# A four-layer graph and expert kernel: one vector operation leaves a router loop, and GpSimd's add no longer waits for VectorE

### Which function is being tuned?

```python
x = x + _L0_gnn_ref(_layernorm(x, axis=-1), adj, ...)   # graph convolutions on 5 groups of the first 25 nodes
x = x + _L0_ffn_ref(_layernorm(x, axis=-1), ...)        # 8 experts, each token uses its best 2
x = x + _L1_gnn_ref(_layernorm(x, axis=-1), adj, ...)   # graph convolution on all 128 nodes
x = x + _L1_ffn_ref(_layernorm(x, axis=-1), ...)        # shared MLP and 4 gated experts
```

```python
gate_scores = jnp.einsum('bsd,ed->bse', x, Wg) + bg
topk_scores, topk_idx = jax.lax.top_k(gate_scores, K)   # K = 2, E = 8
topk_probs = jax.nn.softmax(topk_scores, axis=-1)
```

```python
A_hat = A + jnp.eye(N, dtype=A.dtype)
deg = A_hat.sum(axis=-1)
dis = (deg + EPS) ** (-0.5)
```

### What does the change do?

- In the router loop the operation `mb` (and its step, the twelfth of a turn, so `TK` becomes 11) is taken out. A single operation over the whole tile, 128x1024, does the same sum at the start of VectorE's list in the rank stage, ahead of `iota_l`; TensorE waits for it with a new semaphore `mb_ready`. The tile `mb` is allocated in the rank stage and no longer through both.
- GpSimd's `degrees` no longer waits for `nb_ready`.
- `gnb` moves from the end of turn j to the beginning of turn j + 1, with the buffer and the wait count shifted by one.

```diff
@@ router stage
-            TK = 12
+            TK = 11
@@ GpSimd
                     def degrees(i, p):
-                        pool.wait_ge(nb_ready, i + p + 1)
                         pool.wait_ge(an_loaded[p], 8 * i + 16)
                         pool.wait_ge(deg_ready, i + p + 1)
@@ VectorE, body
                         q = 1 - p
                         b = j - 1
+                        if third:
+                            dve.wait_ge(root_done, j - 1)
+                            nc.vector.scalar_tensor_tensor(nb[p][:, :], mv[p][:, :, 0], -1.0, root[p][:, :],
+                                                           ALU.mult, ALU.mult).then_inc(nb_ready, 1)
...
                             step(same(m1, wd, tv[2]))
-                            after(11)
-                            dve.sem_inc(passed, 1)
-                            step(nc.vector.tensor_tensor(mb[:, bass.ds(RG * c, RG), :], m0, m1, ALU.add))
...
-                        if second:
-                            dve.wait_ge(root_done, j)
-                            nc.vector.scalar_tensor_tensor(nb[q][:, :], mv[q][:, :, 0], -1.0, root[q][:, :],
-                                                           ALU.mult, ALU.mult).then_inc(nb_ready, 1)
@@ rank stage, TensorE
+                    pe.wait_ge(mb_ready, 1)
                     for e in range(E0):
                         last = nc.tensor.matmul(p_tot[:, e:e + 1], mb[:, :, e], ones16[:, 0:1], start=True, stop=True)
@@ rank stage, VectorE
+                    nc.vector.tensor_tensor(mb[:, :, :], mask[0][:, :, :], mask[1][:, :, :], ALU.add)\
+                      .then_inc(mb_ready, 1)
                     nc.vector.tensor_copy(iota_l[:, :, :], ...)
```

More of the change, by code:

```diff
@@ L179, in build @@
         mask = [alloc(lgp, f"mask{k}", [P, B, E0]) for k in range(2)]
-        mb = alloc(lgp, "mb", [P, B, E0], F16)
         dif = alloc(lgp, "dif", [P, B])
@@ L774, in build @@
             pm = alloc(ctx, "pm", [P, B])
+            mb = alloc(ctx, "mb", [P, B, E0], F16)
             tot = alloc(ctx, "tot", [P, E0], F16)
@@ L807, in build @@
             exp_done = sem("s_exp_done")
+            mb_ready = sem("s_mb_ready")
             tot_done = sem("s_tot_done")
```

### What did one profiled run look like?

How to read it: one execution, slowest core, us unless ns; L and a number is a source line. 1 busy time by engine, 2 the same in 40 slices (tenths; PEclk the granted TensorE clock), 3 DMA queues, 4 the chain that set the end, 5 groups by cost and what they waited for, 6 DMA issues and landing times. The chain is left out here.

```text
span 1467.8 us, 27293 instructions
## 1 busy us (share of the span) xinstructions
PE 1262.8 (86%) x6384; PEld 887.8 (60%) x6384; DVE 1133.0 (77%) x4047; ACT 980.8 (67%) x1877; POOL 836.8 (57%) x767
## 2 busy tenths in 40 slices
PE   5887599836499999999999993389999999999998
PEld 4666366624277777777777772245655565556565
DVE  5878488899679999999999984477677777767764
ACT  1233255559389999999999992266666767666674
POOL 3454255450277776777777763666666666666610
PEclk9999655568699999999999996599999999999999
DMA  4665365420122233232222272212222222222210
GB/s 161 189 190 164 97 176 170 132 115 1 47 72 75 80 75 76 79 76 80 77 80 75 80 72 59 56 51 61 71 69 57 69 71 60 59 71 70 58 37 23
DMA packets 136900, 124.08 MB, mean 85 GB/s; under 512 B 14654, under 2 KB 116386, under 8 KB 135715
## 3 DMA queue, kind: packets, MB, share of 16 engines
q1 hardware_dynamic: 119459, 88.03, 19.5%
q0 software_dynamic: 17408, 35.69, 11.2%
HBM read 83.89 MB, written 39.77 MB: 84 GB/s over the span
## 5 line engine op out<-in xcount | busy, mean ns | idle before, releaser
L1059 POOL DMA_INDIRECT exg<-xln_scratch,eidx x288 | 325.5, 1130 | 130.0 <-issue 72.1
L1362 POOL DMA_INDIRECT yg<-expert_rows_scratch,idx x256 | 247.3, 966 | 101.1 <-issue 77.8
L1213 DVE TENSOR_TENSOR ehl<-ehr,ehh 128x512 fp32r<-128x512 f32 x288 | 197.4, 685 | 27.8 <-ACT ehh L1084 27.8
L1081 ACT ACTIVATE ehr<-p_eh,bc 128x512 f32<-128x512 f32 x288 | 198.6, 690 | 26.5 <-PE p_eh L1123 18.9
L1084 ACT ACTIVATE ehh<-ehr 128x512 fp32r<-128x512 f32 x288 | 182.1, 632 | 9.1
L1600 DVE SCALAR_TENSOR_TENSOR xtok<-yg,prob,xtok 128x128 f32 (+1 forms) x256 | 80.3, 348 | 126.8 <-DMA yg<-expert_rows_scratch,idx 119.1
L1369 POOL TENSOR_TENSOR root_l<-pre_l,mhalf 128x4 f32<-128x4 f32 x64 | 80.8, 1263 | 134.7 <-DVE pre_l L1620 134.7
L1121 PE MATMUL p_ey<-ehh,wh 128*128 128x512 f32 x288 | 126.8, 440 | 0.9 <-DVE ehl L1213 0.8
L1121 PE MATMUL p_eh<-exh,wh 128*128 128x512 f32 x288 | 125.7, 437 | 1.5 <-DVE exl L1208 1.5
L1461 PE MATMUL p_lh<-x4t,w 128*128 128x512 f32 x256 | 122.2, 601 | 0.0
L1123 PE MATMUL p_eh<-exh,wl 128*128 128x512 f32 x288 | 114.2, 396 | 0.0
(11 more groups left out here) (213 smaller groups left out, 3055.3 us busy)
## 6 DMA issues: line engine op xcount, KB each, us to landing
expert_rows_scratch<-eyo SPq DMA_DIRECT2D x72, 256.0 KB
xtok<-in_x_tok SPq DMA_DIRECT2D x8, 1024.0 KB, 7.1
an<-in_a_t SPq DMA_DIRECT2D x16, 512.0 KB, 4.4
xln_scratch<-xl SPq DMA_DIRECT2D x16, 512.0 KB, 5.1
at<-in_a_t SPq DMA_DIRECT2D x32, 256.0 KB, 2.9
out<-outx SPq DMA_DIRECT2D x32, 256.0 KB, 2.5
wj<-in_w_grp SPq DMA_DIRECT2D x16, 321.0 KB, 4.3
exg<-xln_scratch,eidx POOLq DMA_INDIRECT x288
```

What stands on the lines that cost most here:

```text
L1059: pool.indirect_dma_start(out=xg[p][:, k, :], out_offset=None, in_=xln_d, in_offset=bass.IndirectOffsetOnAxis(ap=idx[p][:, k:k + 1], axis=0))\
L1081: nc.scalar.activation(hr[c % 2][:, :], p_h[c][:, :], ACT.Relu, bias=bc[p][:, c:c + 1])\
L1213: nc.vector.tensor_tensor(hl[:, c, :], hr[c % 2][:, :], hh[:, c, :].bitcast(F32), ALU.subtract)\
L1362: pool.indirect_dma_start(out=yg[p][:, c, k, :], out_offset=None, in_=y_d, in_offset=bass.IndirectOffsetOnAxis(ap=idx[p][:, c, k:k + 1], a ...
```

### How long did it take before?

| | us |
|---|---|
| median of 3 runs | 1470.21 (1469.63 to 1470.79) |
| the profiled execution's own time | 1469.63 |
| its span, first to last instruction | 1467.8 |
| TensorE, VectorE busy over the span | 1262.8, 1133.0 |
| ScalarE, GpSimd busy over the span | 980.8, 836.8 |
| group stage | 0 to about 161 |
| router stage | about 161 to 295 |
| rank stage | 295 to about 389 |
| expert stage and last stage | about 389 to the end |

### Faster or slower?

Run time went up by 1.6%.

| | us | |
|---|---|---|
| changed kernel, median of 4 | 1493.85 | 1492.27 to 1494.89 |
| kernel before, median of 4, beside it | 1469.92 | 1469.23 to 1470.79 |
| ratio | 1.0162 | 95% interval 1.0144 to 1.0179 |
| span of the profiled execution | 1491.0 | before 1467.8 |

The change costs 23.9 us (1493.85 against 1469.92). The prediction was 1494.7, from a kernel before of 1470.2.

What follows compares the result with a forecast made beforehand. VectorE was taken to bound the router loop, TensorE close second. 16.5 + 6.2 + 0.5 + 1.25 = 24.4 us, on 1469.63 giving 1494.1, with the median 0.6 higher 1494.7; range 1487 to 1500, the forecast's own 1491 to 1499.

Steps and rivals of the forecast that it cites:

- The bound: Router loop: VectorE works through the whole turn, 7.42 us on average; TensorE is a close second at 7.24.
- GpSimd's add follows the power at once: Each router turn: without its wait the add starts +1.94 us after `gpre` starts and lasts 2.35, to +4.29.
- `gnb` is held to the end of the add, `xtok` at +4.22: Router turn, from `gpre`: `gnb` ends at +4.31 us; `xtok` starts at +4.22 instead of +2.70, or +3.05 with the branch.
- 16.5 + 6.2: Router loop's added us: 16.5 for the twelve turns from j = 4 to 15, 6.2 for the first three turns.
- The cause of the hold, two inputs in SBUF: Group stage: VectorE's `dinv`, reading two SBUF tensors beside GpSimd's add, ends with it, 16 of 16, 1137 to 1156 ns.
- The end of the stage, +0.5: Router stage's tail: last `gnb` delays `xl`, transposes and last `p_lg` by 0.8 us; with -0.3 for `mb`, +0.5.
- The -0.3 for the last `mb`: Router stage's tail: the last `mb`, 0.23 us and its wait, leaves the path, saving 0.3 us.
- `mb` in the rank stage, +1.25: Head of VectorE's rank-stage list: one whole `mb` of 1.21 us plus 0.04 for the semaphore, bounds 1.2 and 2.0.
- The hold swallows `mb`, only turns without a hold would keep the 0.46: Router turn: removing `mb` saves nothing extra under the hold, since `gnb` comes after the add begins at +2.17 or +2.63.
- With a hold through the power too, a turn would not become any longer: Router turn: if GpSimd's power also held VectorE, `xtok` would come no later than +4.22 and the sum stay the same.
- the first rival: Router loop: `gnb` gets in before the add or is not held; 2.2 to 5.5 us won, about 1467; chance 0.05.
- TensorE's 7.24 us: Router loop: TensorE's work per turn, read from `p_sel`; VectorE savings beyond 0.2 us a turn may not be had.

Runs made afterwards that it cites:

- e5: Changed kernel, no wait put back, with `gmv` in PSUM instead of SBUF: 1466.19 us beside 1472.65 for the kernel before, ratio 0.9953.
- e6: Changed kernel with GpSimd's add over half its columns (128x512), for timing only: 1475.04 us beside 1470.47 for the kernel before, ratio 1.0032.
- e1: Changed kernel with GpSimd's wait for `gnb` put back: 1465.7 us beside 1472.65 for the kernel before, ratio 0.9955.
- e3: Kernel before with only `mb` moved to the rank stage: 1465.47 us beside 1472.65 for the kernel before, ratio 0.9953.
- e2: Kernel before with only GpSimd's wait for `gnb` taken out: 1503.49 us beside 1472.65 for the kernel before, ratio 1.0207.

### Where the prediction was right and where not, step by step

- **The bound.** VectorE sets the loop: right. ("Almost nothing but its own results" leaves out that `gnb` waits for the power in the first three turns, 5.0 us in all; the sum starts those turns at the power's end, so it isn't touched.) The turn of 8.8 us that followed is 8.76.
- **GpSimd's add follows the power at once.** +1.94 predicted, 250.38 - 248.45 = +1.93 measured, although two waits stand between. Right.
- **`gnb` is held to the end of the add, `xtok` at +4.22.** Measured +4.22 in both kinds of turn, and the branch hides as said. From the first `xtok` to the last `gpre` the loop took 111.5 us (167.11 to 278.61) and takes 134.05 (166.76 to 300.81): 22.55 us more, against 16.5 + 6.2 = 22.7.
- **The cause of the hold, two inputs in SBUF.** Argued from the group stage; shown by e5 with its control and, for its size, e6.
- **The end of the stage, +0.5.** Measured +0.75: from the last `gpre` to the end of the last operation 16.05 us before (278.61 to 294.66) and 16.80 after (300.81 to 317.61). The part through `xl` was right: `p_lg` is at +9.44 (310.25) where it was at +8.66 (287.27), 0.78 later against 0.8. The -0.3 for the last `mb` was not paid out: the last `mask` has 0.50 us idle before it (317.38), in e1 and e3 too. The cause stays open.
- **`mb` in the rank stage, +1.25.** It takes 1.22 us. From the start of the stage to the end of the chain of positions (`prob`) it was 17.91 us (294.95 to 312.86) and is 19.19 (317.90 to 337.09): 1.28.
- **What was wrong, off the sum.** "The hold swallows `mb`, only turns without a hold would keep the 0.46" fails: e2 shows that with `mb` in the loop the turn would be 9.13 us. The prediction kept `gnb` as the held instruction and did not ask which two-input operation stands first in the list after the add begins. The forecast did not use it, because `mb` is gone in the changed kernel.
- **What was wrong beside the page.** "With a hold through the power too, a turn would not become any longer" does not follow. In the kernel before the search goes on under the power, between the earlier trace rows's `wd` at 227.86 and `mask` at 228.88:

```profile
228.12 0.22 DVE L742 TENSOR_TENSOR wd<-wd,cf 128x64 f32<-128x64 f32 x1
```

  If the power held as the add does, the first `wd` would last to +1.97, this second one, also with two SBUF inputs, would fall under the add and last to +4.29, and the rest of the list up to `xtok` would still lie behind it: 1.0 us (from the end of this `wd`, +1.23, to an `xtok` at +2.23 without `mb` and hold). By this estimate a turn would be about 1.1 us longer. The forecast used the hold for the add only, and that is what the traces show.
- **What was wrong in the first rival.** The price of a kernel without a hold was put at about 1467, with TensorE's 7.24 us as a bound. e1, e3 and e5 are about 6.8 us under the kernel before, not 3. Their stages, from the first `xtok` to the end, are 5.0, 4.6 and 5.7 us shorter, which is the upper end of "2.2 to 5.5" and a little more: TensorE cost 0.28 us in e1 and nothing in the loop of e3.
- **How close the total is.** The parts above make 24.6 us (22.55 + 0.75 + 1.28), the two profiled spans differ by 23.2. The rest lies outside what the sum describes: the first `xtok` is 0.35 earlier, and the stages from the first `eidx` on are 1.2 shorter. That the forecast's 24.4 is 0.5 from the measured 23.9 is in this part luck.

Two things stay open. The router and rank stages account for 3.7 of e1's 6.6 us (the router stage 5.00 shorter by 289.67 - 166.83 against 294.95 - 167.11, `mb` 1.28 more). These rows compare e1 with a trace of the kernel before that took 1469.63 us, while beside e1 the kernel before took 1472.65. In three of the four traces taken beside that median the stages from the first `eidx` on are 2.8 to 5.9 us longer than in that trace (e1 1081.8, e2 1084.8, e5 1082.8, but e3 1078.8, against 1078.9). So the missing 2.9 us may lie in stages that the edits do not touch; there is no trace of the kernel before from that chip that would show it. And in the changed kernel those later stages are 1.2 us shorter (1077.7 against 1078.9), which is less than this scatter; no run shows a cause.

### What carries over to other kernels?

A wait that looks useless for the data can keep apart two operations that share a port: ask, before it is dropped, what the freed GpSimd operation will run beside, and look for VectorE operations with two SBUF inputs in that stretch, the first one above all. Price it as the time from that operation's start to the end of GpSimd's, times the turns. Ask also whether anything waits for the freed operation: here e5, with the overlap and no hold, ran no faster than e1. If the overlap is wanted, put one of the small operand tiles into PSUM (e5), or start the GpSimd operation once VectorE is past its two-input operations (the kernel before), and keep the part of the change that pays by itself: here `mb` in one piece after the loop, e3, with 0.9953 of the time of before.

### What did the runs show of the hardware?

- A GpSimd power over 128x8 lasts 1.72 us and holds nothing measurable: `wd` with two SBUF inputs takes 0.23 us beside it. The same is so of a power over 128x128 in the rank stage of the kernel before:

```profile
300.19 20.77 POOL L827 TENSOR_TENSOR dis_g<-deg,mhalf 128x128 f32<-128x128 f32 x1 [16.60 <-DVE deg L923]
312.86 0.29 DVE L951 TENSOR_TENSOR prob<-dif,prob 128x128 f32<-128x128 f32 x1
```

  `prob` has two SBUF inputs, and held to the power's end (320.96) it would have taken 8.1 us. An add over 128x1024 or 128x512 holds to its end. So the length of the GpSimd record does not tell whether it holds; what in the power makes the difference, no run here shows. The Trainium skill, "SBUF — State Buffer", "Who interferes with whom", gives the shared ports to whoever issues first for the whole instruction; these traces agree for the add (2.14 us) and not for the power (0.23 us).
- VectorE's statistics can be written to PSUM and used from there at little cost: `gmv` took 163 ns on average instead of 155, `gpre` 166 either way, and e5 ran in the same time as e1.
